# A two-layer transformer kernel: the work of the first layer issued in another order

**Trace summary.** One profiled execution on the slowest core, in us unless ns is written; L12 is line 12 of the kernel. 1 busy time (PEld: TensorE's weight loads), 2 busy tenths in 40 slices (PEclk: granted clock), 3 DMA queues, 4 the chain that ended last, 5 costly groups with the idle time before them and its releaser, 6 DMA issues.

```text
span 1397.3 us, 28813 instructions
## 1 busy us (share of the span) xinstructions
PE 1314.3 (94%) x7824; PEld 1132.4 (81%) x7824; DVE 896.1 (64%) x2399; ACT 897.4 (64%) x2709; POOL 922.4 (66%) x1075
## 2 busy tenths in 40 slices
PE   4587986799999999999999999999999999999998
PEld 3466764688888888888888888888888888888876
DVE  5355665466666666666666666666666666667742
ACT  3367787466666666666666666666666666666631
POOL 1594614478678777877787777677877787767710
PEclk9899998999999999999999999999999999999999
DMA  6856855244224522442343234423432442232113
GB/s 213 194 153 182 209 138 144 58 133 129 70 66 131 136 66 78 130 113 63 93 130 100 61 95 128 112 68 89 137 96 63 121 134 67 63 70 63 45 35 104
DMA packets 244481, 149.51 MB, mean 107 GB/s; under 512 B 159962, under 2 KB 206426, under 8 KB 243298
## 3 DMA queue, kind: packets, MB, share of 16 engines
q1 hardware_dynamic: 239714, 130.90, 36.5%
q0 software_dynamic: 4608, 16.78, 3.6%
HBM read 118.22 MB, written 29.36 MB: 106 GB/s over the span
## 4 chain that ended last, share of the span: by engine, by line
PE 88%; DMA 3%; POOL 2%; ACT 2%; issue 1%; DVE 1%; SPq 1%; ACTq 0%; DVEq 0%; POOLq 0%
PE bank L1506 7%; PE pair L1494 6%; PE pair L1496 5%; PE pair L1495 5%; PE bank L1519 5%; PE bank L1521 5%; PE bank L1520 5%; PE pair L1314 5%; PE pair L1315 5%; PE pair L1316 5%; PE bank L1451 4%; PE bank L1453 4%; PE bank L1452 4%; PE pair L1506 3%; PE bank L1315 2%; PE bank L1316 2%
## 5 line engine op out<-in xcount | busy, mean ns | idle before, releaser
L660 POOL TENSOR_TENSOR prob<-prob,stats 128x640 f32<-128x640 f32 x256 | 315.9, 1256 | 76.0 <-DVE stats L897 75.9
L1179 ACT ACTIVATE prob<-prob,stats 128x640 f32<-128x640 f32 x256 | 213.1, 832 | 88.8 <-DVE stats L888 85.5
L888 DVE CUSTOM_DVE_ANT_0 prob<-pair,key_mask,stats 128x640 f32<-128x640 f32 x256 | 226.2, 884 | 59.1 <-PE pair L1496 54.0
L649 POOL TENSOR_TENSOR V_l<-kv,V_h 128x512 fp32r<-128x512 f32 x64 | 82.9, 1296 | 134.5 <-ACT V_h L1167 134.5
L1494 PE MATMUL pair<-KT_h,QT_h 128*128 128x320 f32 x512 | 164.8, 322 | 3.0 <-POOL KT_l L655 3.0
L902 DVE TENSOR_TENSOR PT_l<-bank,PT_h 128x512 fp32r<-128x512 f32 x214 | 144.7, 685 | 28.8 <-ACT PT_h L1186 28.8
L1496 PE MATMUL pair<-KT_h,QT_l 128*128 128x320 f32 x512 | 159.3, 311 | 0.0
L1495 PE MATMUL pair<-KT_l,QT_h 128*128 128x320 f32 x512 | 159.2, 311 | 0.0
L1186 ACT ACTIVATE PT_h<-bank 128x512 fp32r<-128x512 f32 x214 | 127.5, 599 | 42.4 <-PE bank L1506 42.4
L854 DVE TENSOR_TENSOR qk<-bank,tabs 128x512 f32<-128x512 f32 x64 | 44.2, 691 | 126.1 <-ACT sq_junk L1128 126.1
L1506 PE MATMUL bank<-ident,prob 128*128 128x128 f32 x856 | 124.7, 272 | 0.0
(11 more groups left out here) (214 smaller groups left out, 3817.8 us busy)
## 6 DMA issues: line engine op xcount, KB each, us to landing
tabs<-tabs_dram SPq DMA_DIRECT2D x64, 256.0 KB, 3.8
kv<-rows_dram SPq DMA_DIRECT2D x64, 256.0 KB, 4.9
kv<-in_v_cache SPq DMA_DIRECT2D x1024, 16.0 KB
rows_dram<-rows_in SPq DMA_DIRECT2D x28, 512.0 KB, 3.4
wst<-in_w_qkv SPq DMA_DIRECT2D x32, 384.0 KB, 4.4
wost<-in_w_o SPq DMA_DIRECT2D x32, 256.0 KB, 3.1
lw_raw<-in_lora_w SPq DMA_DIRECT2D x7, 1024.0 KB, 7.5
qst<-qk_dram SPq DMA_DIRECT2D x48, 128.0 KB, 4.4
```

The source lines that it names most:

```text
L660: e.tensor_tensor(prob[:, h, :], prob[:, h, :], inv2[:, h:h + 1].broadcast_to([P, KEYS]), ALU.mult)\
L888: e.tensor_tensor_reduce(out=prob[:, h, :].rearrange("p (a k) -> p a k", a=2), in0=pair[h % 2][:, :, 0:KEYS // 2], in1=key_mask[:, b, :].r ...
L1179: e.activation(prob[:, h, :], prob[:, h, :], ACT.Exp, bias=nm2[:, h:h + 1], scale=-1.0, accum_out=sum2[:, h:h + 1]).then_inc(ev("ac_exp2"), 1)
```

**Starting point.**

| | before |
|---|---|
| time, median of 3 runs (lowest to highest) | 1397.86 us (1397.32 to 1400.35) |
| the profiled execution: time, span | 1399.05 us, 1397.3 us |
| busy share of the span: PE, DVE, ACT, POOL | 94%, 64%, 64%, 66% |
| mean granted TensorE clock | 0.979 |
| first scores of layer 2 on TensorE | 265.5 us |
| PE busy in 0 to 60, 60 to 200, 200 to 260 us | 29.3, 117.4, 42.8 us |
| DVE busy in the same stretches | 26.2, 86.2, 31.1 us |
| ACT busy in the same stretches | 16.8, 105.9, 43.3 us |

**Computes.**

```python
def _L0_cond_ref(x, weight, adapter_ids):
    w = weight[adapter_ids]
    return jnp.einsum('bsi,boi->bso', x, w)
...
x = x + _L0_attn_ref(_L0_cond_ref(x, L0_cond_weight, itok_B_3_7), L0_attn_wq, L0_attn_wk, L0_attn_wv, L0_attn_wo)
x = x + _L0_ffn_ref(_L0_cond2_ref(x, L0_cond2_Wq, L0_cond2_Wk, L0_cond2_Wv, L0_cond2_Wo, ...), L0_ffn_gate, ...)
return x
```

**Patch.** The loop and its arithmetic stay; what moves is where and on which engine the work of layer 1 is issued.

- Opening: ScalarE makes the first high part of x. VectorE splits weights and x of the second and third sequence alone (`early_split`). GpSimd zeroes one of the two `kbd` and `qst` and makes the rotary angles, and ScalarE the sines before tick 0. TensorE issues the first scores before the third conditioning product. Two loads of low-rank factors, `w_o1`, the norm weights and x are issued later.
- Low-rank factors: from one before the loop and ticks 3, 5, 7 to ticks 2, 4, 6, 8, with two staging tiles for the result.
- Masks: eight single masks in eight ticks; the tables in ticks 31, 36, 39, 44.
- Group weights: a pair of loads every third tick from tick 46, split three ticks after, where one load a tick was issued from tick 50 and split two ticks after.
- VectorE's tick: the copy of the transposed probabilities first, then the maximum, then the rest. ScalarE copies one of eight, not three. The high part of the attention output moves from ScalarE to GpSimd.

```diff
--- before.py
+++ after.py
...
@@ -211,9 +211,12 @@
         TICKS = STEPS + 13
-        FACTORS_AT = (3, 5, 7)
-
-        EVICTED_BY_ACT = (1, 5, 6)
+        FACTORS_AT = (2, 4, 6, 8)
+        MASKS_AT = (12, 13, 15, 20, 21, 23, 28, 29)
+        TABLES_AT = (31, 36, 39, 44)
+        WEIGHTS_AT = 46
+
+        EVICTED_BY_ACT = (6,)
 
...
@@ -429,33 +435,24 @@
             load_lora_weight(1)
-            load_lora_factor(0)
+            e.dma_start(lens_i[:, :], I["lens"].partition_broadcast(P)).then_inc(ev("ld_small"), 16)
+            e.dma_start(inv_freq[:, :], I["inv_freq"].partition_broadcast(P)).then_inc(ev("ld_small"), 16)
             load_gate()
-            load_lora_factor(1)
+            load_x_t(2)
+            load_lora_weight(2)
             store_kT(0)
-            e.dma_start(wo_raw[:, :, :], I["w_o1"]).then_inc(ev("ld_wo"), 16)
+            for part in range(2):
+                store_qT(0, part)
             load_kT(0)
             for part in range(2):
-                store_qT(0, part)
-            load_x_t(2)
-            for part in range(2):
                 load_qT(0, part)
-            load_lora_weight(2)
-            e.dma_start(lens_i[:, :], I["lens"].partition_broadcast(P)).then_inc(ev("ld_small"), 16)
-            e.dma_start(inv_freq[:, :], I["inv_freq"].partition_broadcast(P)).then_inc(ev("ld_small"), 16)
-            e.dma_start(qw[:, :], I["q_norm_w"].partition_broadcast(P)).then_inc(ev("ld_small"), 16)
-            e.dma_start(kw[:, :], I["k_norm_w"].partition_broadcast(P)).then_inc(ev("ld_small"), 16)
-            load_x(0)
-            load_x(1)
-            load_lora_factor(2)
+            load_x_t(3)
+            load_lora_weight(3)
+            load_lora_factor(0)
             for n in range(TICKS):
...
                     store_kT(b + 1)
-                if n == 0:
-                    load_x_t(3)
-                    load_lora_weight(3)
-                    store_lora_factor(0)
                 if s == 1 and b + 1 < B:
@@ -467,21 +464,32 @@
                     load_x(b)
+                if n == 1:
+                    load_lora_factor(1)
+                if n == 3:
+                    e.dma_start(wo_raw[:, :, :], I["w_o1"]).then_inc(ev("ld_wo"), 16)
                 if s == 5 and b + 4 < B:
...
                     load_lora_weight(b + 4)
-                if n in FACTORS_AT:
-                    m = 1 + FACTORS_AT.index(n)
+                if n - 1 in FACTORS_AT:
+                    m = FACTORS_AT.index(n - 1)
                     store_lora_factor(m)
-                    if m == 1:
-                        load_lora_factor(3)
-                if s == 7 and 2 <= b < 6:
-                    store_table(b - 2)
+                    if m < 2:
+                        load_lora_factor(m + 2)
+                if n == 4:
+                    e.dma_start(qw[:, :], I["q_norm_w"].partition_broadcast(P)).then_inc(ev("ld_norm"), 16)
+                    e.dma_start(kw[:, :], I["k_norm_w"].partition_broadcast(P)).then_inc(ev("ld_norm"), 16)
+                if n == 6:
+                    load_x(0)
+                    load_x(1)
+                if n - 1 in TABLES_AT:
+                    store_table(TABLES_AT.index(n - 1))
                 if s == 4 and 0 <= b - 2 < PIECES1:
                     store_rows(b - 2)
-                k = n - (8 * (B - 2) + 2)
-                if 0 <= k < 2 * C:
-                    load_weight(0, k // 2, k % 2)
+                k = n - WEIGHTS_AT
+                if k % 3 == 0 and 0 <= k < 3 * C:
+                    for kind in range(2):
+                        load_weight(0, k // 3, kind)
                 if n == STEPS - 5:
...
@@ -559,20 +571,23 @@
 
-            def oT_low(b):
-                e.wait_ge(ev("ac_oT"), b + 1)
+            def split_oT(b):
+                e.wait_ge(ev("dv_on"), b + 1)
                 since(e, "pe_wo1", b)
+                e.tensor_copy(oT_h[:, :], on[:, :]).then_inc(ev("po_oT"), 1)
+                e.wait_ge(ev("po_oT"), 2 * b + 1)
                 e.tensor_tensor(oT_l[:, :], on[:, :], f32(oT_h[:, :]), ALU.subtract).then_inc(ev("po_oT"), 1)
 
-            def masks():
-                e.wait_ge(ev("ld_small"), 64)
+            def positions():
+                e.wait_ge(ev("ld_small"), 32)
                 e.wait_ge(ev("po_const"), CONSTANT["iota"])
...
                                      op0=ALU.add), "tab")
-                for b in range(B):
-                    e.tensor_scalar(out=key_mask[:, b, 0:CACHED], in0=key_no, scalar1=lens[:, b:b + 1],
-                                    scalar2=MASKED, op0=ALU.is_ge, op1=ALU.mult)
+
+            def mask(b):
+                e.tensor_scalar(out=key_mask[:, b, 0:CACHED], in0=key_no, scalar1=lens[:, b:b + 1],
+                                scalar2=MASKED, op0=ALU.is_ge, op1=ALU.mult)
 
...
@@ -671,30 +689,32 @@
             constants()
-            split_wo1()
-            split_lora_weight(2)
+            zeros()
+            positions()
+            angles()
             for n in range(TICKS):
...
                     split_lora_weight(b + 3)
+                if n == 5:
+                    split_wo1()
                 if s == 3 and 0 <= b - 1 < B:
-                    oT_low(b - 1)
+                    split_oT(b - 1)
                 if s == 0:
...
                         inverse_rows(b - 1)
-                if n == 5:
-                    masks()
-                if n == 13:
-                    angles()
-                if s == 4 and 2 <= b < 6:
-                    table(b - 2)
-                k = n - (8 * (B - 2) + 2) - 2
-                if 0 <= k < 2 * C:
-                    split_weight(0, k // 2, k % 2)
+                if n in MASKS_AT:
+                    mask(MASKS_AT.index(n))
+                if n in TABLES_AT:
+                    table(TABLES_AT.index(n))
+                k = n - WEIGHTS_AT - 3
+                if k % 3 == 0 and 0 <= k < 3 * C:
+                    for kind in range(2):
+                        split_weight(0, k // 3, kind)
                 if s == 6 and 0 <= b - 1 < PIECES1:
...
                 if n == STEPS + 4:
-                    e.memset(eps[:, :], EPS).then_inc(ev("po_eps"), 1)
+                    e.memset(eps[:, :], EPS).then_inc(ev("po_const"), 1)
                     rope_q(0)
...
@@ -746,8 +765,7 @@
                 cols = token_cols(0)
-                x_high(0)
-                e.wait_ge(ev("dv_xh"), 1)
+                e.wait_ge(ev("ac_x0"), 1)
                 e.tensor_tensor(xT_l[:, :, cols], xr[:, :, :], f32(xT_h[:, :, cols]), ALU.subtract)\
@@ -765,21 +783,24 @@
                 e.tensor_copy(lw_h[:, :, :], lw_raw[:, :, :]).then_inc(ev("dv_lw"), 1)
+
+            def early_split(b):
+                cols = token_cols(b)
+                e.wait_ge(ev("ld_lw"), 16 * b)
+                since(e, "pe_cond", b)
+                e.tensor_copy(lw_h[:, :, :], lw_raw[:, :, :]).then_inc(ev("dv_lw"), 1)
                 x_high(b)
-
-            def second_split():
-                cols = token_cols(1)
-                lora_weight_high(1)
-                e.wait_ge(ev("dv_xh"), 2)
+                e.wait_ge(ev("dv_xh"), b)
                 e.tensor_tensor(xT_l[:, :, cols], xr[:, :, :], f32(xT_h[:, :, cols]), ALU.subtract)\
                     .then_inc(ev("x_split"), 1)
+                e.wait_ge(ev("dv_lw"), b)
                 e.tensor_tensor(lw_l[:, :, :], lw_raw[:, :, :], f32(lw_h[:, :, :]), ALU.subtract)\
...
             def lora_factor(m):
-                since(e, "st_leff", 32 * m)
+                since(e, f"st_leff{m % 2}", 32 * (m // 2))
                 e.wait_ge(ev("pe_leff"), m + 1)
-                e.tensor_copy(leff, b2).then_inc(ev("dv_leff"), 1)
+                e.tensor_copy(leff[m % 2], b2).then_inc(ev("dv_leff"), 1)
 
...
@@ -946,18 +967,26 @@
             hT_low(0)
+            early_split(1)
             kT_low(0)
-            second_split()
             qT_low(0)
-            lora_factor(0)
             hT_low(1)
+            early_split(2)
             kT_low(1)
-            lora_weight_high(2)
             max1(0)
...
                 b, s = divmod(n, 8)
-                if s == 0 and 0 <= b - 2 < B:
-                    residual1(b - 2)
+                if 0 <= n - STEP_LAG < STEPS and (n - STEP_LAG) % 8 not in EVICTED_BY_ACT:
+                    pT1_out(n - STEP_LAG)
+                if s == 3 and b + 2 < B:
+                    hT_low(b + 2)
+                if n + 1 < STEPS:
+                    max1(n + 1)
+                if s == 0:
+                    if 0 <= b - 1 < B:
+                        inverse1(b - 1)
+                    if 0 <= b - 2 < B:
+                        residual1(b - 2)
                 if s == 1:
@@ -967,18 +996,15 @@
                     x1T_low(b - 2)
-                if s == 3 and b + 2 < B:
-                    hT_low(b + 2)
-                if s == 7 and b + 2 < B:
-                    kT_low(b + 2)
-                if n + 1 < STEPS:
-                    max1(n + 1)
```

(69 more changed lines are left out.)

**Forecast.** Layer 2 was taken as bound by a nearly full TensorE (94%), layer 1 by waits running from engine to engine. Terms of -12, -5, -7 and -4 us sum to -28 us: 1370 us, range 1350 to 1390.

**Outcome.** Run time went down by 1.2%.

| | before | after |
|---|---|---|
| time, median of 4 runs (lowest to highest) | 1397.59 us (1396.33 to 1400.35) | 1381.12 us (1379.19 to 1383.33) |
| ratio, 95% interval | | 0.9883 [0.9863, 0.9903] |
| the profiled execution: time, span | 1399.05, 1397.3 us | 1379.19, 1377.4 us |
| first scores of layer 2 | 265.5 us | 245.1 us |

The kernel is 16.5 us faster, where 28 us had been forecast. Layer 2 takes 1131.8 us before and 1132.3 us after in the profiles (span less the start of its first scores), so the whole difference lies in layer 1.

A forecast was written before the change was run, and what follows sets the result against it.

The forecast's parts named there:

- The opening: Start of layer 1: scores put ahead, both splits on VectorE, first maximum near 42 us instead of 54.7; about -12 us.
- TensorE's place in line: Start of layer 1: TensorE must finish the third conditioning product before the first scores; priced within the opening's -12 us.
- Masks and sines: Layer 1 from 66.91 us: single masks lift eight in a row off the chain; of 17 us, -5 with the sines' move.
- Group weights: Weight loads of 5.81 and 3.18 us on layer 1's chain: three ticks, some 9 us, per pair hide them; -7 us.
- Order within a tick: Layer 1's ticks: copy and maximum no longer behind other work, ScalarE gives two evictions a sequence to VectorE; -4 us.
- strongest way to a slower kernel: Layer 1's ticks: copy waits for TensorE's transposes, each tick's maxima end one copy later; +44 us, about 1414 us total.

**Why the prediction was right on the direction and too large.**

The kernel got 16.5 us faster (0.9883 [0.9863, 0.9903]) for the forecast 28; 1381 us lies within the forecast range. Three parts, each tried on the kernel before without the other two, account for nearly all of it: loading and splitting the third sequence's weight early took 6.0 us off, single masks together with angles and sines in the opening 4.6 us, and VectorE's order with the new place of the group weights 4.6 us, nearly all of it the weights. No single part carries the result; what they share is work taken out from in front of a step that the loop waits for.

Their ratios, 0.9964, 0.9973 and 0.9951, multiply to 0.9888. That this comes so near to 0.9883 is in part luck: each has an interval of 0.001 to 0.002 to either side, and in the whole change the parts are not worth quite the same. Read from the starts of the ticks (8 to a sequence), the whole change is 4.0 us ahead at tick 8, gains 9.4 us in ticks 8 to 24 (some 2.6 of it because the profiled execution of before was slow there), 3.0 in ticks 24 to 48 and 4.0 from there to layer 2.

**The opening, forecast -12 us.** This is the term that was mis-sized. It counted on the loop's first maximum, VectorE's first work on scores, coming 12 us sooner, and on all of that being kept. The first maximum did come 13.8 us sooner (54.7 to 40.9 us). But at tick 8, the first of the second sequence, only 4.0 us were left (73.4 to 69.4 us): between the maxima of ticks 7 and 8 lie 11.05 us, 1.93 before, because TensorE waited 6.7 us for a low-rank factor's load. The failed step is that an earlier start of the loop was counted as a gain of the whole, without asking whether the loads of the first nine ticks would be there. It is no accident of one load: with the factor loads issued sooner, with the 1 MB output weight issued in the opening, and with both, tick 8 began at 70.8, 70.2 and 69.4 us, behind a factor's store, a factor's load, and the second sequence's query blocks with a store. The change had also put two factor loads and the output weight off from the opening. The kernel that only loaded and split the third weight early left them there: it had moved about 13.9 MB after 60 us where the change had moved 11.3, and reached tick 8 at 66.9 us. That the loads put off are what the loop catches up with is argued from these rates; that none of the three other orders helped was shown. Bytes alone do not set the pace: in 45 to 49.5 us, well before the stall, the DMA share was 0.17, 0.84 in the kernel with the early third weight alone, and the load that TensorE then waited for was issued only at 58.2 us, 39.8 before, after the one queue of issues had stood 5.4 and 3.2 us for the stores of the second sequence's keys and queries. What a second queue would be worth was not tried. Nor was the place of the factor products: the change puts all four into ticks 2 to 8, where one had stood ahead of the loop.

**Scores ahead of the third product.** The forecast named TensorE's place in line first: the first scores stood behind the third sequence's conditioning product. That swap alone measured 1.0000 [0.9989, 1.0011]: TensorE then waited 9.7 us at the product itself. The early load and the split on VectorE, with TensorE's order as before, brought the first maximum to 45.4 us and took the 6.0 us off. What brings it on to 40.9 us in the whole change was not taken apart.

**Masks and sines, forecast -5 us.** The size was right, the reason incomplete. The forecast saw eight masks in a row on GpSimd hold up the end of the first sequence, and counted on single masks to lift that. Single masks alone gave nothing (1.0012 [0.9999, 1.0025]): ticks 8 to 11 fell from 16.3 to 12.5 us, but GpSimd's angles moved back and the inverse rows (the reciprocals of the softmax sums) of the next sequence came 7.6 us late for TensorE. Only with angles and sines in the opening did the kernel take 4.6 us less; ticks 8 to 24 then took 48.3 us (56.4 before, 53.8 with the scores swapped alone), and 47.0 in the whole change. The 17 us of masks on the chain were, as the forecast said, largely hidden: TensorE was busy for 12.1 of them.

**Group weights, forecast -7 us.** The forecast held that loads three ticks ahead of their splits are hidden. The kernel with order and weights alone took 60.9 us from tick 48 to layer 2, 65.6 before: 4.7 us. The whole change took 61.6 us there, and 62.2 to 64.3 with the loads of its opening in another order, so the gain is not a firm one. Three ticks of distance do not hide the loads as assumed. They stand in the queue that also carries the last sequence's queries, so the store of those queries waits for GpSimd's split to free the staging tile, and one weight load, of 5.7 us at 200 us, is still on the chain, of four before.

**Order within a tick, forecast -4 us.** The order of copy and maximum, without the copies moved off ScalarE, changed ticks 24 to 40 from 48.2 to 47.7 us. In the whole change, where copies and the high part of the output also leave ScalarE, they took 46.5 us, and ticks 24 to 48 67.02 for 70.06 us: 3.0 us, somewhat under the forecast. That it is those moves, and not the order, follows by subtraction and was not tried alone. The forecast's strongest way to a slower kernel, maxima that end a copy later in every tick (+44 us), did not come about: a tick took 2.87 us on average, 2.99 before.

**What to carry to other kernels.**

An earlier start of a pipelined loop is worth what is left of it at the first tick that needs data loaded after the start (4.0 of 13.8 us here): list the loads up to there, with their bytes and their place in the order of issue, before counting the gain. Moving one long piece of work away gave nothing here where the next one took its place on the same engine (the masks without the angles); look at what stands behind it. A load that waits for a buffer, or for a store to land, holds every later transfer of its queue.

**What the runs showed of the hardware.**

A small store landed only behind the large loads issued before it. The store of the second sequence's keys goes out in two pieces of 64 KB. In the changed kernel its second piece, issued at 39.29 us, landed at 45.2 us, 0.4 us behind the 512 KB load issued ahead of it at 37.23 us. With the 1 MB output weight in the opening it was issued at 39.90 and landed at 50.4 us, 0.4 us behind that weight, issued at 38.95 us; with the factor loads sooner it landed 0.4 us behind the 512 KB load, and with both moves 0.7 us behind the 1 MB. (What, KB each, us from issue to landing; after, then the kernel with the output weight in the opening.)

```profile
kv<-in_lora_a SPq DMA_DIRECT2D x1, 512.0 KB, 7.6
...
qk_dram<-qkT_l SPq DMA_DIRECT2D x1, 64.0 KB, 5.9
```

```profile
wo_raw<-in_w_o SPq DMA_DIRECT2D x1, 1024.0 KB, 11.1
...
qk_dram<-qkT_l SPq DMA_DIRECT2D x1, 64.0 KB, 10.5
```

A price for each MB ahead does not follow: from issue to landing that piece took 10.5 and 9.3 us with the output weight ahead of it, and 5.9 and 8.9 us without, each in one execution. The Trainium skill, DMA: Bandwidth & Descriptors, section Queues, rings and completion order, says "On each SDMA engine descriptors are consumed in ring order"; by that rule the small store stands behind the large load, and these four traces agree.

GpSimd's pieces of one shape differ: an addition of 128x512 took 1.26 us at 30.6 us after, and 3.39 us at 34.4 us, while VectorE's 2048-wide subtraction ran from 34.35 to 36.6 us. What links the two no run here shows.

```profile
30.61 1.26 POOL L600 TENSOR_TENSOR acc<-acc 128x512 f32<-128x512 f32 x1
...
34.39 3.39 POOL L600 TENSOR_TENSOR acc<-acc 128x512 f32<-128x512 f32 x1
```
